# Windowed attention with experts: q written per head beside zeros, fp32 scores of four heads in one product, and a new order of steps

### What does this kernel compute?

```python
# B=8, N=512, C=128; H=16 heads of D=8; window 32; E=16 experts of I=64, two per token
...
        qkv = x @ qkv_w.T + qkv_b
        qkv = qkv.reshape(B, N, 3, H, D).transpose(2, 0, 3, 1, 4)
        q, k, v = (qkv[0], qkv[1], qkv[2])
        attn = jnp.einsum('bhnd,bhmd->bhnm', q, k) * SCALE
...
        attn = attn + alibi[None]      # slope of the head * (key - query)
        attn = jnp.where(jnp.abs(rel) >= WINDOW_SIZE, -jnp.inf, attn)
        attn = jnp.where(rel > 0, -jnp.inf, attn)
        attn = jax.nn.softmax(attn, axis=-1)
        out = jnp.einsum('bhnm,bhmd->bhnd', attn, v)
        out = out.transpose(0, 2, 1, 3).reshape(B, N, C)
        return out @ proj_w.T + proj_b
...
        router_logits = jax.nn.sigmoid(x @ gate_w + gate_b)
        expert_values, expert_indices = jax.lax.top_k(router_logits, k=TOP_K)
        expert_values = expert_values / jnp.sum(expert_values, axis=-1, keepdims=True)
        hg = jnp.einsum('bsd,edi->bsei', x, experts_wg)
        hu = jnp.einsum('bsd,edi->bsei', x, experts_wu)
        all_outputs = jnp.einsum('bsei,eid->bsed', jax.nn.silu(hg) * hu, experts_wd)
...
        return x + _mlp(x, shared_wg, shared_wu, shared_wd) + expert_weighted
...
    x = _layernorm(x + _L0_attn_ref(x, ...), axis=-1)
    x = _layernorm(x + _L0_ffn_ref(x, ...), axis=-1)
```

### What does the change do?

ACT now writes q out of PSUM four times, once for each head of a group of four, with a scale and a bias that are zero on the rows of the other heads (q_scale, q_bias). One fp32 matmul with 32 rows, 128 columns of weights and 64 columns moving then gives the scores of four heads and one block; the four groups g lie on four row groups, and are issued in pairs (0, 2) and (1, 3) with a wait between the pairs. k is written once as fp32. The three parts, their two subtractions on POOL, the two roundings on ACT, both scratch tensors and all their transfers are gone. In pv the loop over the blocks s, whose outputs lie on different column groups, becomes the innermost one. The first norm is applied by ACT, with a shift, in place of DVE. The order of steps is new on all engines; only that of PE in a turn is shown.

```diff
--- before
+++ after
-    PE=[("scores", 0), ("logits",), ("down", 5), ("logits_t",), ("gate_w", 0), ("qk",), ("down", 6), ("up", 0),
-        ("scores", 1), ("pv", 0), ("gate_w", 1), ("down", 7), ("down", 8), ("up", 1), ("gates_t",),
-        ("gate_w", 2), ("scores", 2), ("up", 2), ("gate_w", 3), ("pv", 1), ("scores", 3), ("gate_w", 4),
-        ("up", 3), ("down", 0), ("up", 4), ("gate_w", 5), ("pv", 2), ("up", 5), ("down", 1), ("gate_w", 6),
-        ("up", 6), ("pv", 3), ("gate_w", 7), ("heads_t",), ("down", 2), ("proj",), ("gate_w", 8), ("up", 7),
-        ("v",), ("down", 3), ("down", 4), ("up", 8), ("x1_t",)],
...
+    PE=[("scores", 0), ("logits",), ("down", 5), ("logits_t",), ("gate_w", 0), ("scores", 1), ("down", 6),
+        ("up", 0), ("down", 7), ("gate_w", 1), ("gates_t",), ("up", 1), ("down", 8), ("gate_w", 2), ("scores", 2),
+        ("up", 2), ("gate_w", 3), ("pv", 0), ("scores", 3), ("up", 3), ("gate_w", 4), ("qk",), ("up", 4),
+        ("gate_w", 5), ("pv", 1), ("up", 5), ("pv", 2), ("gate_w", 6), ("down", 0), ("down", 1), ("pv", 3),
+        ("gate_w", 7), ("heads_t",), ("down", 2), ("proj",), ("down", 3), ("v",), ("up", 6), ("down", 4),
+        ("up", 7), ("gate_w", 8), ("up", 8), ("x1_t",)],
...
-PRE_STEPS = ("qk", "part0", "split", "v", "xb")
+PRE_STEPS = ("qk", "q", "k", "v", "xb")
...
-        qk = sb("qk", [128, 2, N])
-        rest = sb("rest", [128, 2, N])
-        parts = sb("parts", [128, PARTS, 2, N], BF16)
-        q_stack = sb("q_stack", [ROWS, H, N], BF16)
-        k_stack = sb("k_stack", [ROWS, H, N], BF16)
+        k = sb("k", [128, N])
+        q_heads = sb("q_heads", [128, SB, HG, W])
...
-            def store_parts(b):
-                if not is_first(b):
-                    sp.wait_ge(stack_in, STACK * b)
-                    apart(sp)
-                sp.wait_ge(part2_done, b + 1)
-                apart(sp)
-                for dram, n in ((q_dram, PARTS), (k_dram[0:PARTS], PARTS), (k_dram[PARTS:], PARTS - 1)):
-                    sp.dma_start(dram.rearrange("n p t -> p n t"), parts[:, 0:n, 0 if dram is q_dram else 1, :])\
-                        .then_inc(parts_out, 16)
-            def stack(b):
-                sp.wait_ge(parts_out, PARTS_OUT * b + PARTS_OUT)
-                apart(sp)
-                if not is_first(b):
-                    sp.wait_ge(sc_mm, 4 * b)
-                    apart(sp)
-                one = PARTS * HD
-                q_rows, k_rows = (dram.rearrange("n (d h) t -> (n d) (h t)", h=H) for dram in (q_dram, k_dram))
-                for n in range(PARTS):
-                    for dst, src in ((q_stack, q_rows[0:one, :]), (k_stack, k_rows[n * HD:n * HD + one, :])):
-                        sp.dma_start(dst[n * one:(n + 1) * one, :, :].rearrange("p h t -> p (h t)"), src)\
-                            .then_inc(stack_in, 16)
-            store_parts(0)
             load_xt(1)
-            stack(0)
...
-                    elif step[0] == "part0":
-                        pool.wait_ge(part0_done, bp + 1)
-                        pool.tensor_tensor(rest[:, :, :], qk[:, :, :], parts[:, 0], ALU.subtract).then_inc(rest_done, 1)
-                    elif step[0] == "split":
-                        pool.wait_ge(part1_done, bp + 1)
-                        pool.tensor_tensor(parts[:, 2], rest[:, :, :], parts[:, 1], ALU.subtract).then_inc(part2_done, 1)
...
+                        pool.wait_ge(ln1, 4 * ba + 4)
                         pool.tensor_tensor(rstd1[:, :], rstd1[:, :], minus_half[:, :], ALU.pow).then_inc(rstd1_done, 1)
+                        pool.wait_ge(rstd1_done, 2 * ba + 1)
+                        pool.tensor_tensor(shift1[:, :], shift1[:, :], rstd1[:, :], ALU.mult).then_inc(rstd1_done, 1)
...
-                    elif kind == "qk":
+                    elif kind == "k":
+                        act.wait_ge(k_mm, bp + 1)
+                        if not first_pre:
+                            act.wait_ge(sc_mm, 4 * bp)
+                        act.activation(k[:, :], m1[:, :], ACT.Identity, bias=bqkv[:, 1:2]).then_inc(k_out, 1)
+                    elif kind == "q":
+                        h = step[1]
                         act.wait_ge(q_mm, bp + 1)
                         if not first_pre:
-                            act.wait_ge(rest_done, bp)
-                        act.activation(qk[:, 0, :], m0[:, :], ACT.Identity, bias=q_bias[:, 0:1],
-                                       scale=SCALE).then_inc(q_out, 1)
-                        act.wait_ge(k_mm, bp + 1)
-                        act.activation(qk[:, 1, :], m1[:, :], ACT.Identity, bias=bqkv[:, 1:2]).then_inc(k_out, 1)
-                    elif kind == "part0":
-                        act.wait_ge(q_out, bp + 1)
-                        act.wait_ge(k_out, bp + 1)
-                        if not first_pre:
-                            act.wait_ge(parts_out, PARTS_OUT * bp)
-                        act.activation(parts[:, 0], qk[:, :, :], ACT.Copy).then_inc(part0_done, 1)
-                    elif kind == "split":
-                        act.wait_ge(rest_done, bp + 1)
-                        act.activation(parts[:, 1], rest[:, :, :], ACT.Copy).then_inc(part1_done, 1)
+                            act.wait_ge(sc_mm, 4 * bp)
+                        act.activation(q_heads[:, :, h, :], m0[:, :].rearrange("p (s w) -> p s w", w=W), ACT.Identity,
+                                       bias=q_bias[:, h:h + 1], scale=q_scale[:, h:h + 1]).then_inc(q_out, 1)
                     elif kind == "scores":
                         t = step[1]
                         act.wait_ge(sc_mm, 4 * ba + t + 1)
+                        if not (first and t < 2):
+                            act.wait_ge(exp_done, 4 * ba + t - 1)
                         act.activation(sf[:, t % 2], sc[:, :, :, W:2 * W], ACT.Copy).then_inc(own_out, 1)
...
+                    elif kind == "x1":
+                        act.wait_ge(rstd1_done, 2 * ba + 2)
+                        if bf is not None:
+                            act.wait_ge(x1r_done, ba)
+                            act.wait_ge(x1t_mm, ba)
+                        for t in range(T):
+                            last = act.activation(x1[:, t, :], y1[:, t, :], ACT.Identity, scale=rstd1[:, t:t + 1],
+                                                  bias=shift1[:, t:t + 1])
+                        last.then_inc(x1_done, 1)
...
+            dve.tensor_scalar(q_scale[:, :], head_rows[:, :], SCALE, None, ALU.mult).then_inc(const_dve, 1)
+            dve.wait_ge(const_dve, 1)
+            dve.tensor_tensor(q_bias[:, :], q_scale[:, :], bqkv[:, 0:1].broadcast_to([128, HG]),
+                              ALU.mult).then_inc(const_dve, 1)
...
-                    elif kind == "x1":
-                        if not first:
-                            dve.wait_ge(x1r_done, ba)
-                        dve.wait_ge(rstd1_done, ba + 1)
-                        for t in range(T):
-                            last = dve.tensor_scalar(x1[:, t, :], y1[:, t, :], mv1[:, t, 0:1], rstd1[:, t:t + 1],
-                                                     ALU.subtract, ALU.mult)
-                        last.then_inc(ln1, 1)
+                        link = chain(ln1, 4, ba)
+                        mean_and_variance(link, y1, mv1, rstd1)
+                        link(dve.tensor_scalar(shift1[:, :], mv1[:, :, 0], -1.0, None, ALU.mult))
...
                     elif kind == "scores":
                         t = step[1]
-                        pe.wait_ge(stack_in, STACK * ba + STACK)
+                        pe.wait_ge(q_out, HG * ba + HG)
+                        pe.wait_ge(k_out, ba + 1)
                         if not (first and t == 0):
                             pe.wait_ge(fold_done, 4 * ba + t)
-                        for g in range(G):
+                        apart(pe)
+                        for first_pair, pair in ((True, (0, 2)), (False, (1, 3))):
+                            if not first_pair:
+                                pe.wait_ge(pair_mm, 4 * ba + t + 1)
+                                apart(pe)
                             for s in range(SBT):
                                 n = SBT * t + s
                                 k0 = W if n == 0 else 0
-                                for h in range(HG):
-                                    last = pe.matmul(sc[W * h:W * (h + 1), g, s, k0:2 * W],
-                                                     q_stack[:, HG * g + h, W * n:W * (n + 1)],
-                                                     k_stack[:, HG * g + h, W * (n - 1) + k0:W * (n + 1)],
-                                                     start=True, stop=True, tile_position=(0, W * h))
+                                for g in pair:
+                                    r = slice(32 * g, 32 * (g + 1))
+                                    last = pe.matmul(sc[:, g, s, k0:2 * W],
```

(119 more changed lines are left out.)

35 lines of the change are left out of this document (8 added, 27 removed).

### What does the profiler show before the change?

The page is one execution under the profiler, slowest core; times in us unless marked ns, Lnnn a source line. Parts: engine busy times, 40 slices in busy tenths (PEclk is TensorE's granted clock), DMA queues, the critical chain, the costliest instruction groups (busy, mean ns, idle before and its releaser), DMA issues.

```text
span 479.9 us, 13505 instructions
## 1 busy us (share of the span) xinstructions
PE 343.9 (72%) x5352; PEld 268.7 (56%) x5352; DVE 316.9 (66%) x700; ACT 179.0 (37%) x380; POOL 233.7 (49%) x187
## 2 busy tenths in 40 slices
PE   4113563998399777998499949985798767985883
PEld 1003452577267664777377737774576646773572
DVE  0203533985679684987589767978498759776672
ACT  3603224442436153444344353525262533331231
POOL 3303821465627661576436652757158623463082
PEclk9565585899789995999699978998699959997998
DMA  6681175077702982097606870398109720800350
GB/s 194 207 168 34 62 184 111 1 159 204 168 5 59 243 177 75 3 211 198 138 0 142 228 180 0 83 238 172 56 10 255 157 63 5 177 5 20 76 120 27
DMA packets 32029, 55.34 MB, mean 115 GB/s; under 512 B 2880, under 2 KB 20096, under 8 KB 30848
## 3 DMA queue, kind: packets, MB, share of 16 engines
q1 hardware_dynamic: 32000, 54.93, 47.5%
HBM read 44.17 MB, written 10.75 MB: 114 GB/s over the span
## 4 chain that ended last, share of the span: by engine, by line
DMA 39%; DVE 19%; PE 15%; issue 10%; POOL 9%; SPq 5%; ACT 3%; DVEq 0%; POOLq 0%; ACTq 0%
DMA k_stack<-k_parts 25%; DMA k_parts<-parts 14%; PE pd L740 5%; POOL parts L429 4%; SPq L350 3%; DVE ga L617 3%; DVE pt L649 2%; POOL sf L414 2%; DVE sf L639 2%; SPq L335 2%; PE sc L796 2%; POOL p_prev L421 1%; DVE mx L643 1%; DVE y L688 1%; PE m L708 1%
## 5 line engine op out<-in xcount | busy, mean ns | idle before, releaser
L434 POOL TENSOR_TENSOR hid<-hid,gate_rows 128x512 f32<-128x512 f32 x64 | 80.7, 1274 | 48.6 <-DMA gate_rows<-gates_scratch 34.9
L468 ACT ACTIVATE th<-pg 128x512 f32<-128x512 f32 (+1 forms) x72 | 42.9, 596 | 129.2 <-PE pg L710 129.2
L815 PE MATMUL bank<-vbd,p_own 128*32 128x36 f32 x1024 | 62.0, 206 | 26.6 <-POOL p_prev L421 18.1
L414 POOL TENSOR_TENSOR sf<-sf,mx 128x512 f32<-128x512 f32 x32 | 33.5, 1047 | 95.2 <-DVE mx L643 95.2
L815 PEld LDWEIGHTS bank<-vbd,p_own 128*32 128x32 f32 x1024 | 58.2, 116 | 35.5 <-issue 35.4
L421 POOL TENSOR_TENSOR p_prev<-pt,alibi_prev 128x512 f32<-128x512 f32 x32 | 56.2, 1756 | 41.4 <-DVE pt L649 41.4
L740 PEld LDWEIGHTS pd<-wd,hid 128*128 128x128 f32 x512 | 69.2, 207 | 8.9 <-issue 4.3
L740 PE MATMUL pd<-wd,hid 128*128 128x128 f32 x512 | 71.0, 291 | 1.2 <-POOL hid L434 1.2
L819 PE MATMUL bank<-vbd,p_prev 128*32 128x36 f32 x960 | 60.4, 203 | 0.0
L624 DVE SCALAR_TENSOR_TENSOR hid<-ga,pu 128x512 f32<-128x512 f32 (+1 forms) x72 | 49.1, 682 | 15.1 <-PE pu L710 14.1
L819 PEld LDWEIGHTS bank<-vbd,p_prev 128*32 128x32 f32 x960 | 57.1, 117 | 0.0
(11 more groups left out here) (97 smaller groups left out, 643.3 us busy)
## 6 DMA issues: line engine op xcount, KB each, us to landing
gate_rows<-gates_scratch SPq DMA_DIRECT2D x32, 512.0 KB, 8.1
q_stack<-q_parts SPq DMA_DIRECT2D x24, 384.0 KB
k_stack<-k_parts SPq DMA_DIRECT2D x24, 384.0 KB
q_parts<-parts SPq DMA_DIRECT2D x8, 384.0 KB, 8.7
k_parts<-parts SPq DMA_DIRECT2D x8, 384.0 KB, 9.1
xtin<-in_xt SPq DMA_DIRECT2D x8, 256.0 KB, 9.2
xtv<-in_xt SPq DMA_DIRECT2D x8, 256.0 KB, 9.0
xin<-in_x SPq DMA_DIRECT2D x8, 256.0 KB, 9.5
```

What stands on the lines that cost most here:

```text
L414: pool.tensor_tensor(flat, flat, mx[:, t % 2, :].rearrange("p (a w) -> p a w", w=1) .broadcast_to([128, G * SBT, W]), ALU.subtract).then_i ...
L434: pool.tensor_tensor(hid[:, j, :], hid[:, j, :], gate_rows[:, j - 1, :], ALU.mult).then_inc(gated, 1)
L468: act.activation(th[0:rows, j % 2, :], pg[0:rows, :], ACT.Tanh, scale=0.5).then_inc(tanh_out, 1)
L815: last = pe.matmul(dst, p_own[:, t % 2, g, s, :], vbd[:, b_, g].rearrange("p h d -> p (h d)"), start=True, stop=(b_ == 0), tile_position=( ...
```

### How fast was the old version?

| what | value |
|---|---|
| time, median of 3 | 483.09 us (481.69 to 483.25) |
| time of the profiled execution's span | 479.9 us |
| PE busy | 343.9 us (72%) |
| DVE busy | 316.9 us (66%) |
| POOL busy | 233.7 us (49%) |
| ACT busy | 179.0 us (37%) |
| chain that ended last: DMA k_stack<-k_parts | 25% of the span |
| chain that ended last: DMA k_parts<-parts | 14% of the span |
| chain, by engine | DMA 39%, DVE 19%, PE 15%, issue 10%, POOL 9%, SPq 5%, ACT 3% |

### Did it help?

The kernel now needs 8.9% less time.

The changed kernel takes 441.3 us (median of four runs, 438.5 to 446.4) against 483.1 us: the ratio is 0.911, with a 95% interval of 0.907 to 0.915. It was forecast at 427 us, in a range of 404 to 452. Medians here are of all runs of a kernel; ratios leave out slow ones (over 1.5% above its fastest, as the run at 446.4 us), and of the ten runs with only pv's loops put back, half of them slow, the median of the other five is given.

What follows compares the result with a forecast made beforehand. The trip of q and k through memory was taken to bound each turn, with PE and DVE's waits the new bound. Seven turns save 41 us and the fill 15: 483 - 41 - 15 = 427 us, range 404 to 452.

Steps and rivals of the forecast that it cites:

- That the transfers bounded a turn: In a turn's chain of waits, the trip of q and k through memory, some 24 us, is what bounds the turn.
- The fp32 scores: On PE, 64 fp32 matmuls cost 13 us a turn in place of about 4, less where two row groups run together.
- pv: On PE, pv's 248 records cost 14 us; running over four column groups in turn, they could lose 4 to 8 us.
- The turn of 45 us: Turns take 45 us, not 50.8, with PE near 40 to 45 us; seven turns save 41 us.
- The fill: The stretch before the turns, which waits for the same transfers and has no experts, should lose another 15 us.
- The drain: The stretch after the turns keeps its time.
- The way to be slower: Scores cost 20 us a turn, pv gains nothing, PE is full 58 us a turn: about 520 us; slower has chance 0.04.

### Why the forecast of 427 us held, and which of its steps did not

**What the gain is.** The change took the time from 483.1 to 441.3 us (ratio 0.911, 0.907 to 0.915). Its main cause is that q and k no longer travel through memory: the wait for the stacked read ended every turn and held back the first scores by 16 us (they start at 22.0 instead of 37.8 us). Most of this gain is spent on fp32 scores, and the new loop order of pv earns it back. The runs give the account, by medians. In the kernel before, with the transfers left out after the first sequence, the time is 464 us, 19 us less. With the rest of the change added but for its two PE parts (so bf16 scores, old pv loops) it is 434 us; some 18 of these 30 us stand in the fill, 5 to 6 are the first norm on ACT, and the rest, the new order with less work on POOL and ACT, was not taken apart. That the earlier start comes from the missing trip is read from the traces and was not tested alone. The fp32 scores then cost 42 us (476 us), and pv's new loops give 35 back (441 us). Taken in the other order pv's loops give 19 us (415 us) and the fp32 scores cost 26.

**That the transfers bounded a turn: right, but too large.** The forecast took them, 24 us of a turn's chain, as what held the turn, with PE as the next bound. With the transfers alone away the turn fell by 3.0 us, from 51.5 to 48.5, with PE busy some 41 us of it, and it did not fall further when PE got 38 us less pv work in all (49.6 us a turn, 467 us in all; 1.75 us of a turn went to a product on DVE that now ran beside POOL): behind the transfers stood a second chain, nearly as long, through router, gates and norm, in the old order. A share of the chain is not what removing it is worth; the next chain is.

**The fp32 scores: right in size on PE.** Forecast were 13 us a sequence in place of 4, less with row groups side by side; measured are 10.7 in place of 3.3 us (85.65/8 and 26.57/8).

**pv: the saving was right, the base was misread.** The forecast took 14 us of pv a sequence, adding the busy times of its two groups of records, and a loss of 4 to 8 us. The two groups alternate and each covers the other, so their sum counts the time twice; all instructions on pv's tile together show 64.2 us for the whole kernel, 8.0 us a sequence, which fell to 3.4, a saving of 4.6. The forecast also gave this no weight of its own. It is worth 35 us in the changed kernel, since PE is full there, 19 us with bf16 scores, and nothing in the kernel before, which took 490 us with it.

**The turn of 45 us: this step failed.** It measured 47.5 us, and seven turns gave 28 us and not 41. The forecast put PE at 40 to 45 us of a turn, with some waits besides. Its own terms, 42 us, 9 more for the scores and 4 to 8 less for pv, make 43 to 47 us before any wait, less only what row groups side by side might save, so a turn of 45 us left the waits little or no room. PE is busy 45.2 us in the mean of the seven turns (40.8 before) and idle for 2.3 us. A single turn's busy time lies between 39.0 and 50.2 us for nearly the same instructions, by the granted clock: in the one turn at full clock, 2.4 GHz, the turn takes 43.2 us; with a mean clock of 0.80 it takes 51.9 us. The forecast had no term for the clock, but the mean over the turns moved only from 0.90 to 0.88, which is an estimated 1 us of PE's 45 and not the whole miss.

**The fill: forecast 15 us less, measured 9.9.** The first scores start 15.8 us earlier, but they then run in fp32, at a mean granted clock of 0.54 from there to the fill's end; with bf16 scores the fill is 58.6 us, 7 us less. Nor did they start when q and k were ready, at 11.8 us: PE's program first waits for the experts' weights to be split on DVE, until 21.8 us, a wait that the forecast did not have. **The drain**, forecast as unchanged, lost 1.6 us.

**The way to be slower** was 20 us a turn for the scores with nothing from pv, about 520 us. With pv's loops put back it took 476 us, still a little faster than before: the scores' work on PE is 10.7 us a sequence, about half of 20.

The total held because the range was wide enough: the turns and the fill both fell short in the same direction, by 13 and 5 us, and the drain gave 1.6 us back.

### What carries over to other kernels?

When the longest wait of the chain goes, ask at once for the next one: here 24 us of waiting in a turn were worth 3 us of it, and most of the rest came with an earlier start. The same edit (pv's loops) was worth 35, 19 or nothing, depending on whether PE was full, so price an edit in the kernel that the whole change leaves behind. Take the busy time of a stage from all instructions on its tile together, since groups of pipelined matmuls that alternate can't be added.

### What did the runs show of the hardware?

**Neighbouring matmuls on different column groups cost less than half.** With the same 1,984 fp32 records of 128 rows and 32 columns of weights, pv took 64.2 us of PE with neighbours on one column group and 27.5 us with the four groups in turn: 32 and 14 ns a record. The loop order alone did this: put into the kernel before, it took pv's PE time from 64.2 to 27.0 us. It also moves apart the two matmuls that add up in the same place of PSUM, which stood one behind the other; no run separates this from the column groups. The Trainium skill says of independent tiles that different ones can load weights and multiply at once (TensorEngine Tiling (Array Packing), Key Properties); by that rule the trace agrees.

**Two row groups in turn cost less than an estimate by columns.** Sixteen records of the scores, with 128 columns of weights and 64 moving, take 1.06 us in the chain at full clock, 66 ns each; eight of "down", 128 and 128, take 0.89 us, 111 ns each. An estimate by columns from "down" (64 + 128 of 128 + 128, of 111 ns) is 83 ns for the scores. That the difference is overlap of the two row groups is not shown, as no run issues one group at a time. The Trainium skill has it that different row tiles cannot access one PSUM bank at the same time (TensorEngine Tiling (Array Packing), Restrictions and Gotchas), which fits the pairing of groups in this kernel; no run here tried other pairs.

**The granted clock also falls while PE is busy.** Stretches of the changed kernel, columns as before:

```profile
200.00:204.00 4.00, 4.00 (x31) 3.73 (x31) 2.32 (x13) 0.80 (x3) 1.49 (x3) 1.00 0.00 0
204.00:208.00 4.00, 3.29 (x16) 2.07 (x14) 1.94 (x3) 3.85 (x13) 3.56 (x5) 1.00 0.00 0
208.00:212.00 4.00, 3.46 (x37) 3.03 (x38) 2.06 (x3) 3.89 (x11) 2.40 (x2) 0.83 0.00 0
212.00:216.00 4.00, 4.00 (x16) 2.90 (x16) 1.58 (x4) 1.78 (x5) 1.05 (x1) 0.50 0.67 180
...
228.00:232.00 4.00, 3.85 (x39) 3.05 (x38) 3.90 (x7) 2.11 (x4) 1.25 (x2) 0.89 0.39 90
232.00:236.00 4.00, 3.88 (x77) 2.85 (x75) 3.26 (x7) 1.46 (x3) 2.64 (x2) 0.68 1.05 208
```

And of the kernel before, around the wait for the transfers:

```profile
228.00:232.00 4.00, 0.99 (x4) 0.72 (x4) 3.96 (x5) 0.89 (x4) 2.88 (x3) 0.85 1.04 209
232.00:236.00 4.00, 0.56 (x39) 0.43 (x42) 0.97 (x2) 1.72 (x5) 1.27 (x1) 0.50 0.64 163
```

Before, the clock fell to 1.2 GHz (0.50) while PE was busy 1.6 of 8 us. In the changed kernel it fell at a junction of two turns with PE busy 6.8 of 8 us (204 to 212 us), and again in the row from 228 us with PE busy 3.85 of 4 us; the 32-row scores were running or had just run both times. With these scores in bf16 the clock still fell, and the turns' mean clocks were 0.79 to 0.92, so fp32 scores are not what every fall needs; whether the 32-row scores bring one was not tried. The Trainium skill tells of a clock that is low by default and released by activity (TensorE: Matmul & The Clock Gate, What's actually happening); the rows of before agree, and in the changed kernel the clock fell all the same with PE busy in nearly the whole row.

**DVE's work lasts longer beside POOL's.** A DVE product of 195 ns lasted 1.94 us when it fell into a subtraction of 2.18 us on POOL, and the first norm's pieces took 1,300 ns each on DVE beside a busy POOL. Where the norm was put back on DVE in the changed kernel, earlier in the turn, a piece took 336 ns in the median and 1,281 ns at most. The Trainium skill calls the port pair that the two share an exclusive lock (SBUF — State Buffer, Who interferes with whom); by that rule the trace agrees.
